# Cross attention scores: the low-part product on 64 rows of the array, with the query halves copied by transfers

## What was changed

The low part of the queries is multiplied with the high part of the keys alone, as products of 64 rows. For this the second half of the keys (c = 1) stands the other way round: `key_rows(h, c)` gives the rows of the high part. The two high products of a block come first, then the two low ones, on different rows and into different banks. The product of low part and low part is no longer made. ACT writes each high part of the queries once and DVE each low part once; the copies on the other 64 rows are made by SyncE with four transfers per unit (64 partitions x 512 elements of 4 bytes, 128 KB each), and POOL's copies are gone.

```diff
--- before.py
+++ after.py
@@ -227,9 +227,8 @@
         misc_out = sem("misc_out")
         half_out = sem("half_out")
         mh_ok = sem("mh_ok")
-        qlo_ok = sem("qlo_ok")
-        q_low = sem("q_low")
-        q_ok = sem("q_ok")
+        qh_twin = [sem("qh_twin0"), sem("qh_twin1")]
+        ql_twin = [sem("ql_twin0"), sem("ql_twin1")]
         v_ok = sem("v_ok")
         sx_ps = sem("sx_ps")
         max_ok = sem("max_ok")
@@ -356,8 +355,18 @@
 
             if isinstance(unit, int) and (unit, name) in FIRST_JOBS:
                 before_ = FIRST_JOBS[:FIRST_JOBS.index((unit, name))]
-                return sum({"k": 2, "q": 4, "v": 0}[n[0]] for _, n in before_)
-            return unit * 8 + {"k0": 0, "k1": 2, "q": 4}[name]
+                return sum({"k": 2, "q": 2, "v": 0}[n[0]] for _, n in before_)
+            return unit * 6 + {"k0": 0, "k1": 2, "q": 4}[name]
+
+        def lows(unit):
+
+            if isinstance(unit, int) and unit == 0:
+                return sum(n[0] in "kq" for _, n in FIRST_JOBS[:FIRST_JOBS.index((0, "q")) + 1])
+            return unit * 3 + 3
+
+        def key_rows(h, c):
+
+            return slice(64 * (h ^ c), 64 * (h ^ c) + 64)
 
         block = ctx.enter_context(nc.Block())
 
@@ -389,10 +398,26 @@
             sp.dma_start(wraw[:, 1], ins["wx"][1]).then_inc(wx_in, 16)
             sp.wait_ge(x1_ok, NT)
             sp.dma_start(bo2[:], ins["bo2"]).then_inc(bo_in, 16)
+            def twin_q(unit, b):
+                for h in range(2):
+                    rows, other = slice(64 * h, 64 * h + 64), slice(64 - 64 * h, P - 64 * h)
+                    sp.wait_ge(mh_ok, halves(unit, "q") + h + 1)
+                    sp.dma_start(q_hh[other, b, h].bitcast(F32), q_hh[rows, b, h].bitcast(F32)).then_inc(qh_twin[h], 16)
+                    if h == 0:
+                        sp.wait_ge(half_out, lows(unit))
+                    else:
+                        sp.wait_ge(misc_out, place(unit, "q") + 1)
+                    sp.dma_start(q_ll[other, b, h].bitcast(F32), q_ll[rows, b, h].bitcast(F32)).then_inc(ql_twin[h], 16)
+
+            twin_q(0, 0)
             with sp.Fori(0, PAIRS - 2) as p:
+                twin_q(p * 2 + 1, 1)
                 sp.wait_ge(wx_used, p + 1)
                 sp.wait_ge(wx_in, p * 16 + 32)
                 load_pair(p + 2)
+                twin_q(p * 2 + 2, 0)
+            for unit in range(UNITS_X - 3, UNITS_X):
+                twin_q(unit, unit % 2)
 
             sp.wait_ge(o_free, 2 * UNITS_X + 1)
             sp.dma_start(wg[:], ins["wg"].rearrange("(k p) e -> p k e", p=P)).then_inc(gate_in, 16)
@@ -526,16 +551,6 @@
                 pool.wait_ge(wo_ok, pair + 1)
                 pool.sem_inc(wx_used, 1)
 
-            def double_q(unit, b):
-
-                pool.wait_ge(qlo_ok, unit)
-                pool.sem_inc(pool_go, 1)
-                pool.tensor_copy(q_ll[0:64, b, 1], q_ll[64:P, b, 1].bitcast(F32)).then_inc(q_low, 1)
-                pool.wait_ge(q_low, unit)
-                pool.sem_inc(pool_go, 1)
-                pool.tensor_copy(q_ll[64:P, b, 0], q_ll[0:64, b, 0].bitcast(F32)).then_inc(q_ok, 1)
-                pool.wait_ge(q_ok, unit + 1)
-
             def split_v(unit, b, a, base):
                 half = v_hl[:, b, 4 * a:4 * a + 4]
                 split(half[:, :, :, 0], half[:, :, :, 1], v_raw[:, a].rearrange("p (k h d) -> p k h d", k=4, h=2), base,
@@ -566,7 +581,6 @@
                 base = p * PER_PAIR + first_split
                 for b in range(B):
                     unit, nu = p * 2 + b, p * 2 + b + 1
-                    double_q(nu, 1 - b)
                     if b == 0:
                         split_w(p + 1, base, WK, wk_ok, [(wx_in, p * 16 + 32), (misc_ps, place(nu, "k1") + 1)])
                     add_o(unit * 2, 0, unit)
@@ -582,7 +596,6 @@
             psteps[0] = 0
             end_base = first_split + (PAIRS - 1) * PER_PAIR
             unit = UNITS_X - 2
-            double_q(unit + 1, 1)
             add_o(unit * 2, 0, unit)
             for a in range(2):
                 split_v(unit + 1, 1, a, end_base)
@@ -759,15 +772,14 @@
             def high_q(unit, b, heads_=(0, 1)):
                 act.wait_ge(misc_ps, place(unit, "q") + 1)
                 for h in heads_:
-                    for rows in (slice(64 * h, 64 * h + 64), slice(64 - 64 * h, P - 64 * h)):
-                        act.activation(q_hh[rows, b, h], banks[64 * h:64 * h + 64, MISC], ACT.Copy, scale=SCALE_X)\
-                            .then_inc(mh_ok, 1)
+                    rows = slice(64 * h, 64 * h + 64)
+                    act.activation(q_hh[rows, b, h], banks[rows, MISC], ACT.Copy, scale=SCALE_X).then_inc(mh_ok, 1)
 
             def high_k(unit, b, c, heads_=(0, 1), bank=MISC):
                 act.wait_ge(misc_ps, place(unit, f"k{c}") + 1)
                 for h in heads_:
                     rows = slice(64 * h, 64 * h + 64)
-                    act.activation(k_st[rows, b, h, c * 512:c * 512 + 512], banks[rows, bank], ACT.Copy)\
+                    act.activation(k_st[key_rows(h, c), b, h, c * 512:c * 512 + 512], banks[rows, bank], ACT.Copy)\
                         .then_inc(mh_ok, 1)
 
             def copy_v(unit, a):
@@ -1163,26 +1175,20 @@
                                   nT_h[:, :, cols].rearrange("p k (t n) -> p t k n", n=P).bitcast(F32),
                                   ALU.subtract).then_inc(nTl2_ok, 1)
 
-            def low_q(unit, b, heads_=(0, 1), doubled=False):
+            def low_q(unit, b, heads_=(0, 1)):
                 for h in heads_:
-                    rows, other = slice(64 * h, 64 * h + 64), slice(64 - 64 * h, P - 64 * h)
-                    dve.wait_ge(mh_ok, halves(unit, "q") + 2 * h + 2)
-                    if doubled:
-                        dve.scalar_tensor_tensor(q_ll[other, b, h], banks[rows, MISC], SCALE_X,
-                                                 q_hh[rows, b, h].bitcast(F32), ALU.mult, ALU.subtract)
+                    rows = slice(64 * h, 64 * h + 64)
+                    dve.wait_ge(mh_ok, halves(unit, "q") + h + 1)
                     dve.scalar_tensor_tensor(q_ll[rows, b, h], banks[rows, MISC], SCALE_X, q_hh[rows, b, h].bitcast(F32),
                                              ALU.mult, ALU.subtract).then_inc(misc_out if h else half_out, 1)
-                if 1 in heads_:
-                    dve.wait_ge(misc_out, place(unit, "q") + 1)
-                    dve.sem_inc(q_ok if doubled else qlo_ok, 1)
 
             def low_k(unit, b, c, heads_=(0, 1), bank=MISC):
                 cols = slice(c * 512, c * 512 + 512)
                 for h in heads_:
-                    rows, other = slice(64 * h, 64 * h + 64), slice(64 - 64 * h, P - 64 * h)
+                    rows = slice(64 * h, 64 * h + 64)
                     dve.wait_ge(mh_ok, halves(unit, f"k{c}") + h + 1)
-                    dve.tensor_tensor(k_st[other, b, h, cols], banks[rows, bank], k_st[rows, b, h, cols].bitcast(F32),
-                                      ALU.subtract).then_inc(misc_out if h else half_out, 1)
+                    dve.tensor_tensor(k_st[key_rows(h, 1 - c), b, h, cols], banks[rows, bank],
+                                      k_st[key_rows(h, c), b, h, cols].bitcast(F32), ALU.subtract).then_inc(misc_out if h else half_out, 1)
 
             def max_x(head, h, q):
                 dve.wait_ge(sx_ps, head * QB + q + 1)
@@ -1218,7 +1224,7 @@
             for j in range(TILES):
                 low_x2(j)
             low_k(0, 0, 1, bank=O_BANK)
-            low_q(0, 0, doubled=True)
+            low_q(0, 0)
             for t in range(TILES, NT):
                 norm_x2(t)
             max_x(0, 0, 0)
@@ -1537,14 +1543,17 @@
             def score(head, unit, b, h, q, prologue=False):
                 if q == 0:
                     pe.wait_ge(misc_out, place(unit, "q") + 1)
-                    pe.wait_ge(q_ok, unit + 1)
+                    pe.wait_ge(qh_twin[h], unit * 16 + 16)
+                    pe.wait_ge(ql_twin[h], unit * 16 + 16)
                 if not prologue or q >= 2:
                     pe.wait_ge(ex_ok, head * QB + q - 1)
                 for c in range(2):
-                    dst = banks[:, S_BANK + 2 * (q % 2) + c]
-                    keys = k_st[:, b, h, c * 512:(c + 1) * 512]
-                    pe.matmul(dst, q_hh[:, b, h, q * P:(q + 1) * P], keys, start=True, stop=False)
-                    mm = pe.matmul(dst, q_ll[:, b, h, q * P:(q + 1) * P], keys, start=False, stop=True)
+                    pe.matmul(banks[:, S_BANK + 2 * (q % 2) + c], q_hh[:, b, h, q * P:(q + 1) * P],
+                              k_st[:, b, h, c * 512:(c + 1) * 512], start=True, stop=False)
+                for c in range(2):
+                    rows = key_rows(h, c)
+                    mm = pe.matmul(banks[:, S_BANK + 2 * (q % 2) + c], q_ll[rows, b, h, q * P:(q + 1) * P],
+                                   k_st[rows, b, h, c * 512:(c + 1) * 512], start=False, stop=True)
```

## The program it belongs to

```python
qh = (q @ Wq).reshape(B, N, NUM_HEADS, HEAD_DIM).transpose(0, 2, 1, 3)
kh = (kv @ Wk).reshape(B, M, NUM_HEADS, HEAD_DIM).transpose(0, 2, 1, 3)
vh = (kv @ Wv).reshape(B, M, NUM_HEADS, HEAD_DIM).transpose(0, 2, 1, 3)
scores = jnp.einsum('bhnd,bhmd->bhnm', qh, kh) * scale
attn = jax.nn.softmax(scores, axis=-1)
out = jnp.einsum('bhnm,bhmd->bhnd', attn, vh)
```

## Where the time went without the edit

| | before |
|---|---|
| median of 3 runs | 983.63 us (982.81 to 986.54) |
| profiled execution, its own time | 982.87 us |
| its span in the profile | 981.1 us |
| PE busy | 910.2 us (93%) |
| DVE busy | 689.6 us (70%) |
| ACT busy | 618.6 us (63%) |
| POOL busy | 342.7 us (35%) |
| from 300 to 400 us (cross attention): PE, DVE, ACT, POOL busy | 98.6, 83.3, 89.8, 32.4 us |
| granted TensorE clock there | 1.00 |
| 256 KB transfer of the output, issue to landing | 2.5 us |

### One profiled run, no edit

One profiled execution on the slowest core, in us unless ns is written; L12 is line 12 of the kernel. 1 busy time (PEld: TensorE's weight loads), 2 busy tenths in 40 slices (PEclk: granted clock), 3 DMA queues, 4 the chain that ended last, 5 costly groups with the idle time before them and its releaser, 6 DMA issues.

```text
span 981.1 us, 16375 instructions
## 1 busy us (share of the span) xinstructions
PE 910.2 (93%) x4948; PEld 737.7 (75%) x4948; DVE 689.6 (70%) x1017; ACT 618.6 (63%) x1159; POOL 342.7 (35%) x423
## 2 busy tenths in 40 slices
PE   3399895999999999999999999998989999999997
PEld 3278784778788777878787787696768888888886
DVE  6457577788888888888888888556645555555555
ACT  2477664798988999889899988764323223332232
POOL 4244342233432233343322423163234344444440
PEclk9789997999999999999999999999999999999999
DMA  4000000000000000000000000001043333333331
GB/s 151 0 1 2 0 0 0 17 18 1 15 1 0 16 0 16 0 16 0 0 0 0 0 0 1 9 27 33 1 134 112 112 112 112 107 108 104 108 109 52
DMA packets 15035, 36.71 MB, mean 37 GB/s; under 512 B 2945, under 2 KB 5633, under 8 KB 14882
## 3 DMA queue, kind: packets, MB, share of 16 engines
q1 hardware_dynamic: 15010, 36.40, 11.6%
HBM read 35.21 MB, written 1.18 MB: 37 GB/s over the span
## 4 chain that ended last, share of the span: by engine, by line
PE 64%; DVE 14%; issue 11%; ACT 8%; POOL 1%; DMA 1%; DVEq 0%; ACTq 0%; POOLq 0%; SPq 0%
PE banks L1818 8%; PE banks L1817 8%; PE banks L1816 8%; PE banks L1556 6%; DVE nmax L1189 3%; DVE pT_l L1195 3%; PE banks L1567 3%; PE banks L1746 3%; PE banks L1449 3%; PE banks L1747 3%; PE banks L1748 3%; PE banks L1568 3%; PE banks L1546 3%; PE banks L1547 3%; DVE k_st L1184 2%
## 5 line engine op out<-in xcount | busy, mean ns | idle before, releaser
L1195 DVE TENSOR_TENSOR pT_l<-banks,pT_h 128x512 fp32r<-128x512 f32 x256 | 168.1, 686 | 60.1 <-ACT pT_h L787 56.0
L1189 DVE TENSOR_REDUCE nmax<-banks 128x1 f32<-128x1024 f32 x128 | 156.7, 1224 | 9.6 <-PE banks L1547 3.5
L1556 PEld LDWEIGHTS banks<-ident,probs 128*128 128x128 f32 x1024 | 121.3, 141 | 46.4 <-DVE pT_l L1195 22.1
L1556 PE MATMUL banks<-ident,probs 128*128 128x128 f32 x1024 | 149.9, 274 | 5.1 <-DVE pT_l L1195 2.6
L787 ACT ACTIVATE pT_h<-banks 128x512 fp32r<-128x512 f32 x256 | 144.6, 596 | 9.3 <-PE banks L1556 5.1
L781 ACT ACTIVATE probs<-banks,nmax 128x1024 f32<-128x1024 f32 x128 | 142.6, 1114 | 6.3 <-DVE nmax L1189 5.2
L1567 PE MATMUL banks<-pT_h,v_hl 128*128 128x512 f32 x256 | 120.5, 471 | 3.6 <-DVE pT_l L1195 3.3
L553 POOL TENSOR_TENSOR o_all<-o_all,o_low 64x512 f32 (+1 forms) x32 | 41.2, 1288 | 205.9 <-ACT o_low L794 205.9
L1816 PE MATMUL banks<-nT_h,wf_h 128*128 128x512 f32 x272 | 106.7, 392 | 2.5 <-POOL wf_l L611 2.5
L910 ACT ACTIVATE hid_h<-hid 128x512 fp32r<-128x512 f32 x68 | 43.0, 633 | 104.3 <-DVE hid L1321 97.3
L1325 DVE TENSOR_TENSOR hid_l<-hid,hid_h 128x512 fp32r<-128x512 f32 x68 | 67.6, 994 | 57.3 <-ACT hid_h L910 57.3
(11 more groups left out here) (232 smaller groups left out, 1944.8 us busy)
## 6 DMA issues: line engine op xcount, KB each, us to landing
cb<-comb_rows SPq DMA_DIRECT2D x30, 512.0 KB, 4.0
wf_raw<-wf_dram SPq DMA_DIRECT2D x34, 384.0 KB, 4.3
wraw<-wx_dram SPq DMA_DIRECT2D x8, 384.0 KB, 3.1
x_sb<-x_dram SPq DMA_DIRECT2D x2, 512.0 KB, 4.0
ctxT<-ctxT_dram SPq DMA_DIRECT2D x1, 1024.0 KB, 7.4
out_dram<-y_out SPq DMA_DIRECT2D x4, 256.0 KB, 2.5
wqkv<-wqkv_dram SPq DMA_DIRECT2D x1, 384.0 KB, 5.6
wp<-wp_dram SPq DMA_DIRECT2D x1, 256.0 KB, 6.1
```

The costliest lines, as they stand in the source:

```text
L1189: dve.tensor_reduce(nmax[:, h * QB + q:h * QB + q + 1], banks[:, S_BANK + 2 * (q % 2):S_BANK + 2 * (q % 2) + 2] .rearrange("p a n -> p (a ...
L1195: dve.tensor_tensor(pT_l[:, kb % 4], banks[:, PT_BANK + kb % 2], pT_h[:, kb % 4].bitcast(F32), ALU.subtract).then_inc(pTl_ok, 1)
L1556: mm = pe.transpose(banks[:, PT_BANK + kb % 2, q * P:(q + 1) * P], probs[:, h, q, kb * P:(kb + 1) * P], ident[:])
```

## On the chip

Change in run time: +0.54%.

The changed kernel took 990.45 us (median of 6 executions, 986.49 to 991.38), the kernel before 984.37 us beside it: 1.0054 times the time, 95% interval 1.0031 to 1.0076. (The ratio is not quite that of the two medians, which lie 6.1 us apart.) It became slower by about half a per cent where 975 us, 0.9% faster, had been forecast.

A forecast was written before the change was run, and what follows sets the result against it. In cross attention the chain of waits was put on PE for about 13 of 29 us, otherwise mostly ACT and DVE. From 983.6 us, minus 10 for ACT copies, 1 or 2 given back by DVE, nothing for PE: 975 us, between 958 and 991.

The forecast's parts named there:

- The relief of ACT: Cross attention: two of four query copies per unit leave ACT, 0.59 us each; 0.6 us per unit counted, about 10 us over 16.
- The transfers: Low half ready at 419.25 us, first read at 425.11, so two 2.5 us transfers in a row fit; first unit: nothing gained.
- I count nothing for PE, at best 0.1 us per block: Score block on PE: 0.92 us before; overlap saves 0.23, entering and leaving 64-row form costs about 0.1 each, leaving 0.9.
- a saving on PE counts in about 13 of 29 us, one on ACT or DVE in the rest: Cross attention unit of 28.9 us: chain of waits on PE from 419.91 to 432.65 us, otherwise mostly on ACT and DVE.
- The strongest way to the other side: Low products don't overlap: each block about 0.3 us longer, 38 us over 128, half counts, minus 10: 993 us; slower: 0.20.

## Review

### Why the prediction was wrong

The main cause of the measured outcome is the 64-row form of the low products. The same kernel took 975.97 us with all low products on 128 rows and 990.45 us with them on 64: the form costs 14.5 us, more than the 8.6 us by which the kernel with the transfers and 128 rows is quicker than the one before. The prediction counted nothing for the form.

**The relief of ACT was sized rightly.** Forecast were 10 us less, with 1 or 2 given back, for two copies of 0.59 us per unit that leave ACT. With the transfers and 128-row products alone the kernel took 975.97 us, 8.6 us less than before and 1 us from the forecast time. That forecast was in effect one of a kernel without the 64-row products. The 8.6 us hold more than the copies on ACT: GpSimd's copies left too, and the order of the products changed. No run takes these apart.

**The transfers were judged rightly.** Each lands 2.2 or 2.3 us after its issue. In the unit looked at, the one of the low half was issued at 426.22 us, and the first low product that reads it starts at 433.06 us on the chain. Ahead of the first scores PE idles 3.8 us for them, and it idled 4.3 us for the copies before. With the first unit's copies made by the engines again and everything else as changed, the time was 989.38 us, against 990.45 us.

**The step that failed: "I count nothing for PE, at best 0.1 us per block".** That the two low products overlap was right. But the steps into and out of the 64-row form were set at about 0.1 us each against 0.23 us gained, 0.90 us for the block. Measured are 0.98 us for the block, and 0.06 us more for the four turns behind it (0.41 instead of 0.35). Up to the product with the values it is 1.39 us with 64 rows and 1.26 us with 128: 0.13 us more here, 0.12 us in the median over some 90 blocks. Since the overlap saves 0.23 us, one step in and one out cost about 0.35 us together: 0.09 us on the way in (0.55 instead of 0.46 us for the two high products), which is what was forecast, and 0.26 us on the way out, 0.20 us of it until the turns start and 0.06 us in them. So it is the step out that was mis-sized. The rows of self attention from which both steps were read can't give them: the 0.34 us lie between two products that are both of 64 rows, which is no step in, and the 0.33 us end at a single bf16 product, so what falls on four turns was not in view. When the pair was made twice in each block, the second pair added 0.23 us, so the cost belongs to the steps and not to the products. The trace shows the steps at the loads of the weights. With all products on 128 rows the load of the first low weights starts 0.22 us ahead of its product and that of the first turn 0.06 us ahead. With 64 rows both start together with their product, and ahead of the low weights the loading stands still for 0.35 us. The Trainium skill, "TensorEngine Tiling (Array Packing)", section "Key Properties", states both halves: "Changing tiling mode (not just tile) drains the TensorE", and tiles on different rows work in parallel. The trace agrees with the second half (0.50 us for both). Loads that no longer start ahead at either change fit the first; that it is a drain no run here shows. The 0.35 us are this case's price of the two changes.

**What the forecast made of a cost on PE: "a saving on PE counts in about 13 of 29 us, one on ACT or DVE in the rest".** The chain of waits divided the unit in that way before the change. In the steady part, 0.12 us in each of the 119 blocks from the first to the last copy of an output is about 14 us of new PE work. Without the relief, with the form alone, 6.1 us of it counted (433.5 to 439.6 us), which is near the forecast share. With the relief 10.4 us counted (424.6 to 435.0 us). The relief takes away the waits in which a cost on PE could hide; in the changed kernel the chain from 405 to 434 us holds nothing but PE. So the share was read rightly and applied to a kernel in which it no longer held. Over the whole kernel this can't be seen: the form costs 14.5 us with the relief and 13.2 us without it (997.74 against 984.54 us), the relief is worth 8.6 us without the form and 7.3 us with it, and the differences are within what the intervals leave open. Some 7 of the 13.2 us of the form alone are not in the steady part of its profiled execution; the executions of low mean clock that carry them have no trace.

**What the prediction did not have: a second spell of low clock, some 2 to 5 us.** In the profiled execution of the changed kernel TensorE ran at 1.2 GHz from about 181 to 194 us, between the first scores and the first steady unit, where before it ran at 2.4 GHz. With the first five score blocks on 128 rows and the other 123 on 64, the profiled execution had no spell and the time was 985.83 us instead of 990.45 us, 1.0013 times the kernel before (0.9997 to 1.0029). The other way round it is worth less: with the first five blocks alone on 64 rows the spell was there in full in the profiled execution, and the time was 977.87 us against 975.97 us, with intervals that overlap. In both kernels PE had been at 1.2 GHz shortly before, had come back to 2.4 GHz near 175 to 177 us and had then idled 1.2 us for a copy of the keys; in the profiled execution of the changed kernel the clock fell again behind that, in that of the kernel before it didn't. The five blocks make the spell likelier; they don't bring it each time. Of five profiled executions with these blocks on 64 rows two had it for about 13 us, two for about 3.4 us and one not at all, and a mean clock of 0.970 or less was found in 17 of 27 executions with 64 rows there and in 4 of 47 with 128. By what property of the blocks they do it (half the rows, the gaps at the steps, the later return to full clock) was not tried.

**The sum.** Relief and transfers -8.6 us, 64-row form in the steady units +10.4 us, the spell of low clock +4.6 us: +6.4 us, against 6.1 us measured. That it comes so close is in part luck: the first and last terms are differences of medians, the second is one of two profiled executions, and by the reverse experiment the last term would be 1.9 us.

**The strongest way to the other side** was given as 993 us, for products that don't overlap. The time came near it, but not for that reason: they overlap.

### What to carry to other kernels

Two half-height products side by side save one product's time, here 0.23 us for 512 columns, and one trip into the 64-row form and back costs about 0.35 us: a single pair between products of full height loses. By the same two figures, as an estimate, two pairs in one trip would gain about 0.1 us; no run put two different pairs there. When a change bundles a relief of one engine with a new form on another, price and try them one at a time; here the relief alone was worth 8.6 us and the bundle lost 6.1 us. A share of the time in which an engine is on the chain of waits holds for the kernel it was read from: once another engine is relieved, look again at how long the limiting engine idles.

### What the runs showed of the hardware

- Two products on different rows and into different banks take the time of one: the trace shows 0.50 us for both together, and a second pair behind the first added 0.23 us, as much as one product of 128 rows. The Trainium skill, "TensorE: Matmul & The Clock Gate", section "Part 3: Packing small matmuls — row/col tiling", states such overlap for other sizes; the trace agrees for 64 rows and 512 columns.
- Part of the price of the 64-row form falls on full-height work behind it: four turns of 128 columns took 0.41 us instead of 0.35.
- At a change between 128-row and 64-row products the next weights are not loaded ahead: their load started with their product, where between 128-row products it started 0.22 us (ahead of a low product) or 0.06 us (ahead of the turns) earlier.
- Half-height products in five blocks made a return of TensorE to 1.2 GHz likelier, in a stretch in which it had only just come back to 2.4 GHz: the mean granted clock was 0.970 or less in 17 of 27 executions with them and in 4 of 47 without.
- Transfers of 128 KB within the chip's own memory, four per unit, cost nothing that the steady part shows: with 128-row products it became 8.9 us shorter with them.
